# Late half of x in eight loads, square roots a group later, last sums put off, 24 channels summed by TensorE

## The chip, the cores and the metric

The kernel runs on one core of a Trainium2 chip. The metric is the device time of one execution in microseconds (us). The core has five engines that run side by side and wait for each other by semaphores: TensorE (PE, matmuls, with its weight loads as PEld), VectorE (DVE), ScalarE (ACT), GpSimd (POOL) and SyncE (SP), and 16 DMA engines that all queues share.

## The reference, cut to what matters

The input x is (4, 64, 256, 64) in float32: four images, 64 channels, 256 by 64 positions. Everything is float32.

```python
x = x + conv_block(_ln_c(x))        # _ln_c: normalise over the 64 channels at each position
#   conv_block: y = 7x7 depthwise conv (one filter per channel) + bias
#               y = layernorm over channels, scale and shift
#               h = gelu(y @ w1.T + b1);  y = h @ w2.T + b2;  y * ls
t = to_tokens(x)
t = t + ffn(_ln_t(t))               # Wx = t @ W.T, batch-normalised; y_t = sigmoid(Wx_t + y_(t-1) @ V.T)
x = from_tokens(t)
```

The change touches the first half of this: the channel statistics of x (mean and variance over 64 channels), the normalisation, the convolution and the mean and variance over the channels of its result.

## The kernel before, in words

The four images are handled as two pairs. The tensor `field` holds x of both pairs in SBUF (128 partitions; 264 numbers for each channel and pair-half), later the convolution's result in the same place. The program has these stages:

- Load: SyncE loads the first pair in eight pieces of 8 channels (`x_first_in`), four tap matrices, then the first half of the second pair in two loads of 16 channels (`x_in[0]`, `x_in[1]`). The other half of the second pair is loaded by ScalarE from within `keep_conv`, in two loads of 16 channels behind the first four channels of the convolution.
- Statistics of x: ScalarE squares x in pieces of 4 channels (`square_x`, line 646), VectorE adds the squares up (`sum_x2`), and the plain sums are made partly by TensorE with an identity matrix (`add_x`, line 1260) and partly by VectorE (`sum_x`). `ON_TENSOR` says how many channels of each pair go to TensorE. All additions of VectorE are recorded at line 825, those into PSUM with `bank_tw` as output. `variance` (lines 869 to 871) makes the variance, ScalarE's `root` (line 652) the square root, `inverse` (line 875) its reciprocal.
- Normalisation: `norm_x` (lines 884 and 885), 8 channels at a time by VectorE. GpSimd then copies the halo rows of 4 channels at a time (`load_halo`, line 378).
- Convolution: for each channel TensorE runs three products of float32, each recorded as two matmuls: two at line 1284, one at line 1286. Its tap matrix (192 KB) comes through a ring of four buffers, loaded by SyncE (`load_taps`, line 392) as soon as the channel four places earlier is done. The result goes to one of four PSUM banks. ScalarE copies it out twice (`keep_ring`, lines 660 and 663: the value, and its square), and only then may TensorE use the bank again (`conv_kept`).
- Sums of the result: for each group of eight channels `sum_conv` adds squares (and, for the second pair, values) once ScalarE has copied them; `sum_first_conv` adds the values of the first pair later. `total` and `conv_variance` finish a pair, followed by `root` and `inverse`.
- Blocks: 64 blocks of 512 columns: VectorE scales (line 1029), TensorE turns (line 1324), multiplies up (1334) and down (1366), ScalarE applies gelu, and so on. The first block needs the first pair's inverse root. The last four channels of the convolution stand behind the first block's turn on TensorE.
- The recurrence over tokens (lines 1417, 1181 and 781) and the output.

The order on each engine is written out by hand: each engine runs its own list, so an instruction that waits holds back all behind it on the same engine. On VectorE a loop over six groups does: `sum_conv` of the group, two `sum_x2`, `norm_x` of the chunk three further on, and from the third group on a part of `sum_x`. On ScalarE each group of the first pair's first six is: four channels copied, a square of 4 channels of the second pair, four channels copied, a square.

## Time and profile before

| | |
|---|---|
| time, three runs | 757.81, 759.61, 759.91 us (median 759.61) |
| the profiled execution | 757.03 us, of which the span of instructions is 755.1 us |
| TensorE busy | 677.5 us (90% of the span) |
| VectorE busy | 620.8 us (82%) |
| ScalarE busy | 490.6 us (65%) |
| GpSimd busy | 274.5 us (36%) |
| mean granted TensorE clock | 0.963 of full speed |

The page divides the span into 40 equal slices of 18.9 us and gives the busy share of each in tenths (9 is 90% or more):

```profile
PE   6974999779996899999999899999999997799992
DVE  5894599999999587888888788886888878788887
ACT  6532777435663587777777577775777774587882
PEclk9986999979998999999999999999999999899997
DMA  9958777557775313444444444434444445649995
```

The first 14 slices are the statistics, the normalisation and the convolution; from the 15th to about the 33rd the blocks run; the recurrence and the output follow. A digit is an average: a slice with a 9 for VectorE and a 9 for TensorE may still hold a wait that matters.

### The profile page before, as it was taken

What the parts mean: (1) busy time and instruction counts of PE and PEld (TensorE: products, weight loads), DVE (VectorE), ACT (ScalarE), POOL (GpSimd) and SP (SyncE); (2) the same over time, 40 slices, a digit from 0 to 9 for tenths busy, and PEclk for the clock granted to TensorE, in tenths of its full rate; (3) what the DMA queues carried; (4) which work ended last, traced back from release to release, by engine and by line L of the source; (5) the groups of instructions that cost most, each with busy time, mean ns of one, the idle gap of its engine ahead of it and who ended that gap; (6) DMA issues with size and microseconds to landing.
All of it is one profiled execution on the core that took longest, in us unless ns stands there. A gap on an engine that the chain in (4) does not pass through costs nothing.

```text
span 755.1 us, 13012 instructions
## 1 busy us (share of the span) xinstructions
PE 677.5 (90%) x2939; PEld 395.8 (52%) x2939; DVE 620.8 (82%) x1037; ACT 490.6 (65%) x851; POOL 274.5 (36%) x259
## 2 busy tenths in 40 slices
PE   6974999779996899999999899999999997799992
PEld 5863887568885634444444344443344443466661
DVE  5894599999999587888888788886888878788887
ACT  6532777435663587777777577775777774587882
POOL 1651343135342003223223223222232235019995
PEclk9986999979998999999999999999999999899997
DMA  9958777557775313444444444434444445649995
GB/s 372 369 131 280 193 193 183 140 122 193 201 198 132 108 29 98 127 127 149 134 140 143 112 133 146 140 127 126 135 145 140 134 146 181 256 161 339 419 404 202
DMA packets 76366, 136.08 MB, mean 180 GB/s; under 512 B 14736, under 2 KB 49104, under 8 KB 74784
## 3 DMA queue, kind: packets, MB, share of 16 engines
q1 hardware_dynamic: 69152, 121.26, 49.1%
q0 software_dynamic: 6880, 10.01, 5.9%
q10 hardware_dynamic: 288, 4.33, 1.7%
q8 instruction: 13, 0.21, 0.1%
q14 instruction: 33, 0.27, 0.1%
HBM read 92.08 MB, written 33.80 MB: 167 GB/s over the span
## 4 chain that ended last, share of the span: by engine, by line
PE 64%; DVE 26%; issue 4%; DMA 3%; ACT 2%; DVEq 0%; POOL 0%; ACTq 0%; SPq 0%; POOLq 0%
PE bank_h L1334 15%; PE bank_o L1366 15%; PE bank_h L1417 9%; PE bank_tw L1359 8%; DVE arena L825 8%; PE bank_h L1284 4%; DVE bank_tw L825 4%; DVE field L884 4%; PE bank_o L1260 4%; PE bank_y L1324 4%; PE bank_tw L1316 3%; DVE field L885 3%; DMA arena<-in_taps 2%; PE bank_h L1286 2%; DVE bank_h L1181 1%
## 5 line engine op out<-in xcount | busy, mean ns | idle before, releaser
L600 POOL TENSOR_TENSOR arena<-t_var,half 128x8 f32<-128x8 f32 x64 | 105.8, 1652 | 292.4 <-DVE t_var L1045 292.4
L1284 PE MATMUL bank_h<-field,arena 128*128 (+1 forms) x512 | 142.8, 403 | 33.6 <-DMA arena<-in_taps 14.4
L726 ACT ACTIVATE arena<-bank_h,b_all 128x1024 f32<-128x1024 f32 x128 | 136.5, 1131 | 0.0
L1284 PEld LDWEIGHTS bank_h<-field,arena 128*128 128x128 f32 x512 | 100.4, 201 | 57.1 <-issue 35.7
L1334 PE MATMUL bank_h<-y_t,w_c 64*128 64x512 f32 x512 | 128.7, 621 | 1.4 <-ACT arena L726 1.4
L1366 PE MATMUL bank_o<-arena,w_s 128*64 128x512 f32 x512 | 124.0, 605 | 0.3 <-DVE arena L1109 0.3
L378 POOL DMA_DIRECT2D arena<-field x128 | 78.6, 619 | 123.3 <-PE bank_h L1286 102.5
L660 ACT ACTIVATE field<-bank_h,dwb 128x256 f32 (+1 forms) x128 | 60.9, 476 | 82.8 <-PE bank_h L1286 82.5
L1181 DVE SCALAR_TENSOR_TENSOR bank_h<-field,bn,bank_h 128x256 f32<-128x256 f32 (+1 forms) x188 | 76.4, 459 | 13.9 <-PE bank_h L1417 12.1
L1109 DVE SCALAR_TENSOR_TENSOR arena<-bank_o,cols,arena 128x512 f32<-128x512 f32 x64 | 48.1, 751 | 39.3 <-PE bank_o L1366 38.4
L1286 PE MATMUL bank_h<-arena 96*128 96x256 f32 x256 | 79.7, 393 | 0.0
L356 POOL TENSOR_TENSOR arena<-arena,field 128x1024 f32<-128x1024 f32 x30 | 69.5, 2370 | 25.9 <-ACT field L781 25.9
L745 ACT ACTIVATE bank_tw<-bank_tw 128x512 f32<-128x512 f32 x62 | 36.1, 582 | 62.7 <-DVE t_sum L1061 62.6
L1366 PEld LDWEIGHTS bank_o<-arena,w_s 128*64 128x64 f32 x512 | 31.2, 136 | 84.9 <-issue 84.9
L1029 DVE TENSOR_TENSOR arena<-field 128x512 f32 (+1 forms) x64 | 68.5, 1070 | 4.4 <-PE bank_y L1324 4.3
L1359 PE MATMUL bank_tw<-arena,w_diag 128*128 128x512 f32 x118 | 66.3, 644 | 5.0 <-DVE arena L1074 4.7
L1334 PEld LDWEIGHTS bank_h<-y_t,w_c 64*128 64x128 f32 x512 | 44.5, 188 | 43.5 <-issue 43.3
L1417 PE MATMUL bank_h<-field,v_diag 128*128 (+1 forms) x248 | 62.3, 395 | 3.8 <-ACT field L781 2.6
L781 ACT ACTIVATE field<-bank_h,bn 128x256 f32 (+1 forms) x128 | 55.4, 475 | 13.5 <-DVE bank_h L1181 12.9
L739 ACT ACTIVATE arena<-arena 128x512 f32<-128x512 f32 x63 | 39.8, 631 | 34.0 <-DVE arena L1109 33.8
L663 ACT ACTIVATE arena<-bank_h,dwb 128x256 f32 (+1 forms) x128 | 60.2, 471 | 0.0
L1286 PEld LDWEIGHTS bank_h<-arena 96*128 96x128 f32 x256 | 51.2, 200 | 7.8
(138 smaller groups left out, 939.1 us busy)
## 6 DMA issues: line engine op xcount, KB each, us to landing
arena<-in_taps SPq DMA_DIRECT2D x128, 192.0 KB, 2.9
arena<-in_x_blocks SPq DMA_DIRECT2D x64, 256.0 KB, 2.7
t_dram<-arena SPq DMA_DIRECT2D x64, 256.0 KB, 2.9
arena<-t_dram SPq DMA_DIRECT2D x32, 512.0 KB, 6.2
out<-arena SPq DMA_DIRECT2D x32, 512.0 KB, 5.4
arena<-r_dram SPq DMA_DIRECT2D x120, 128.0 KB, 2.9
arena<-field POOLq DMA_DIRECT2D x128, 73.5 KB, 3.2
field<-in_xa SPq DMA_DIRECT2D x8, 1056.0 KB, 12.0
```

Of the source, the lines that this page charges most:

```text
L356: return eng.tensor_tensor(at, at, by_strip[:, strip], ALU.add)
L378: return eng.dma_start(halo[to:to + HALO_F * R_IN, k, :, to_at:to_at + HALO_RUN], slots_of[source:source + HALO_F * R_IN, m, bass.ds(2 * i ...
L600: pool.tensor_tensor(r, t_var[:, (k - 5) % 4, :].rearrange("p (t g) -> p t g", g=2), half[:].rearrange("p (t g) -> p t g", g=2), ALU.pow). ...
L726: nc.scalar.activation(hidden[:, kk % 2, q, :], bank_h[q][:], ACT.Gelu_apprx_tanh, bias=b1_all[:, q:q + 1]).then_inc(gelu_done, 1)
L825: return dve.tensor_tensor(out, a, b, ALU.add)
L1181: last = dve.scalar_tensor_tensor(to, wx, bn[:, 6:7], to, ALU.mult, ALU.add)
L1284: pe.matmul(conv_out[j], tap_ring[:, j, shift * P:(shift + 1) * P], strips[:, m, c, :, :, shift:shift + R_OUT], start=(shift == 0), stop=F ...
L1286: pe.matmul(conv_out[j], tap_ring[0:HALO, j, 2 * P:3 * P], halo_strips[:, group, j, :, :, 0:R_OUT], start=False, stop=True).then_inc(conv_ ...
L1334: last = pe.matmul(bank_h[q][:, g * BLOCK:(g + 1) * BLOCK], w1_c[gp, q * P:(q + 1) * P], y_t[gp, kk, :], start=True, stop=True)
L1359: pe.matmul(bank_w, w_diag[:], t_norm, start=True, stop=True).then_inc(wx_done, 1)
L1366: last = pe.matmul(bank_o[g * C:(g + 1) * C, :], w2_s[:, q, :], hidden[:, kk, q, g * BLOCK:(g + 1) * BLOCK], start=(q == 0), stop=(q == 1))
L1417: pe.matmul(pre[lane], v_diag[:], y, start=True, stop=True).then_inc(vy_done[lane], 1)
```

## The change

It has four parts, and small edits that belong to them.

1. The second half of x of the second pair (channels 32 to 63) is loaded in eight loads of 4 channels, each with a semaphore of its own (`x_late_in`), issued by ScalarE one behind each half group of copies in groups 0 to 3. `second_x` waits for whichever semaphore covers a channel.
2. `ON_TENSOR[1]` is 24, not 16: TensorE sums 24 channels of the second pair, the last eight behind `x_in[1]`; VectorE sums 40 instead of 48, in parts that begin at channels 24, 32, 40 and 52.
3. The root of the second pair's variance of x stands one half group later on ScalarE (behind the first four channels of group 7), and the root of the first pair's convolution variance stands behind group 14 (counted over both pairs) instead of ahead of it. TensorE gets a wait for `var_ready` ahead of the weight products that overwrite `bank_y`.
4. On VectorE the group sums of the second pair's groups 4, 5 and 6 move ahead of the first pair's sums of groups 5 and 6 and 7, and of the root's inverse.

```diff
--- before.py
+++ after.py
@@ -50,7 +50,7 @@
 CHUNK = 8
 BOTH = 2 * SLOT
 
-ON_TENSOR = (C - LOAD, C // 4)
+ON_TENSOR = (C - LOAD, 24)
 QUAD = 4
 GROUP = 8
 GROUPS = C // GROUP
@@ -238,7 +238,8 @@
         x_first_in = [sem(f"x_first_in{k}") for k in range(C // LOAD)]
         halo_zeroed = sem("halo_zeroed")
         halo_in = [sem(f"halo_in{k}") for k in range(HALO_RING)]
-        x_in = [sem(f"x_in{k}") for k in range(C // LATE_LOAD)]
+        x_in = [sem(f"x_in{k}") for k in range(2)]
+        x_late_in = [sem(f"x_late_in{k}") for k in range(HALF // SQUARES)]
         bias_in, weights_in, v_in, zeroed, consts = sem("bias_in"), sem("weights_in"), sem("v_in"), sem("zeroed"), sem("consts")
         taps_in = [sem(f"taps_in{k}") for k in range(TAP_RING)]
         chain, setup_pe = sem("chain"), sem("setup_pe")
@@ -364,6 +365,10 @@
         def by_row(ap):
             return ap.rearrange("p (x t) -> p x t", t=BT)
 
+        def second_x(eng, c):
+
+            eng.wait_ge(x_in[c // LATE_LOAD] if c < HALF else x_late_in[(c - HALF) // SQUARES], 16)
+
         def load_x(eng, m, start, channels, done):
             at = start * BOTH
             eng.dma_start(field[:, m * C * BOTH + at:m * C * BOTH + at + channels * BOTH],
@@ -641,7 +646,10 @@
             def square_x(n):
 
                 m, piece = divmod(n, PIECES)
-                act.wait_ge(x_in[piece // (PIECES // 4)] if m else x_first_in[piece // 2], 16)
+                if m:
+                    second_x(act, piece * SQUARES)
+                else:
+                    act.wait_ge(x_first_in[piece // 2], 16)
                 reused(act, square_summed, n, 4 if n < EARLY_SQUARES + 2 else 2)
                 nc.scalar.activation(square_at(n), flat(inner[:, m, piece * SQUARES:(piece + 1) * SQUARES]),
                                      ACT.Square).then_inc(squared1, 1)
@@ -673,9 +681,9 @@
                 if g_squares(m, g):
                     for i in (0, CONV_RING):
                         keep_ring(m, g, half, i)
-                        if (g, i) == (0, 0):
-                            for k in range(2, C // LATE_LOAD):
-                                load_x(act, 1, k * LATE_LOAD, LATE_LOAD, x_in[k])
+                        late = g * GROUP + i
+                        if late < HALF:
+                            load_x(act, 1, HALF + late, SQUARES, x_late_in[late // SQUARES])
                         square_x(EARLY_SQUARES + 2 * g + i // CONV_RING)
                     return
                 with rolled(act, 0, GROUP, CONV_RING) as i:
@@ -691,9 +699,13 @@
             for g in range(GROUPS):
                 if g == 1:
                     act.wait_ge(square_summed, EARLY_SQUARES)
-                keep_conv(0, g, g % 2)
-                if g == GROUPS - 2:
+                if g == GROUPS - 1:
+                    act.wait_ge(conv_summed, g - 1)
+                    keep_ring(0, g, g % 2, 0)
                     root(1, inverses[1])
+                    keep_ring(0, g, g % 2, CONV_RING)
+                else:
+                    keep_conv(0, g, g % 2)
             for g in range(2):
                 keep_conv(1, g, g % 2)
             with rolled(act, 2, GROUPS - 2, 2) as i:
@@ -707,8 +719,8 @@
                 nc.scalar.activation(by_row(y_t[:, kk % 2, :]), turned(bank_y[:]), ACT.Copy).then_inc(y_t_ready, 1)
 
 
+            keep_conv(1, GROUPS - 2, 0)
             root(2, r_slots[:, 0])
-            keep_conv(1, GROUPS - 2, 0)
             act.wait_ge(conv_summed, NP * GROUPS - 2)
             keep_ring(1, GROUPS - 1, 1, 0)
             keep_y(0, 0)
@@ -827,9 +839,9 @@
             def sum_x(start, end):
 
                 chunks = [flat(inner[:, 1, c:c + SQUARES]) for c in range(start, end, SQUARES)]
-                dve.wait_ge(x_in[(end - 1) // LATE_LOAD], 16)
+                for c in range(start, end, SQUARES):
+                    second_x(dve, c)
                 if start == ON_TENSOR[1]:
-                    dve.wait_ge(x_in[start // LATE_LOAD], 16)
                     link(add(x_chunk, chunks[0], chunks[1]))
                     chunks = chunks[2:]
                 for chunk in chunks:
@@ -977,6 +989,7 @@
             for n in range(PIECES, EARLY_SQUARES):
                 sum_x2(n)
             scale_weights()
+            x_parts = (24, 32, 40, 52, C)
             for g in range(6):
                 sum_conv(0, g)
                 for n in range(EARLY_SQUARES + 2 * g, EARLY_SQUARES + 2 * g + 2):
@@ -984,7 +997,7 @@
                 if g + 3 < GROUPS:
                     norm_x(0, g + 3)
                 if g >= 2:
-                    sum_x(ON_TENSOR[1] + 12 * (g - 2), ON_TENSOR[1] + 12 * (g - 1))
+                    sum_x(x_parts[g - 2], x_parts[g - 1])
             variance(means[1], inverses[1], inverses[1], EPS_CHANNEL, scratch1)
             inverse(1, inverses[1])
             norm_x(1, 0)
@@ -1008,17 +1021,17 @@
             sum_first_conv(4)
             sum_conv(1, 3)
             norm_x(1, 7)
+            sum_conv(1, 4)
             sum_first_conv(5)
-            sum_conv(1, 4)
+            sum_conv(1, 5)
             sum_first_conv(6)
             sum_first_conv(7)
             total(sums[:, 0, :], y_acc)
             conv_variance(0, y_acc[:, 2])
             dve.wait_ge(normed1, NP * C)
             dve.memset(t_r, 0.0).then_inc(r_zeroed, 1)
-            sum_conv(1, 5)
+            sum_conv(1, 6)
             inverse(2, r_slots[:, 0])
-            sum_conv(1, 6)
 
             def scale_y(n, kk):
 
@@ -1287,7 +1300,9 @@
                               start=False, stop=True).then_inc(conv_done, 1)
 
             pe.wait_ge(x_in[0], 16)
-            add_x(1, 0, ON_TENSOR[1], True, True)
+            add_x(1, 0, LATE_LOAD, True, False)
+            pe.wait_ge(x_in[1], 16)
+            add_x(1, LATE_LOAD, ON_TENSOR[1] - LATE_LOAD, False, True)
             pe.wait_ge(halo_zeroed, 1)
             conv(0, 0, 0, True)
             conv(0, TAP_RING, 1)
@@ -1300,6 +1315,7 @@
 
             pe.wait_ge(weights_in, 16 * WEIGHT_DMAS)
             pe.wait_ge(consts, 3)
+            pe.wait_ge(var_ready, 2)
             pe.matmul(bank_y[:, 0:HID], same_g[:], w1_g, start=True, stop=True)
             pe.matmul(bank_y[:, HID:HID + H], same_g[:], wt_8, start=True, stop=True)
             for q in range(2):
```

**ScalarE in group 0 of the first pair.** `field<-in_xa` is a load of x, `bank_h` the convolution's result, `x_in1` the semaphore of the second early load. Before:

```order
L663 ACTIVATE arena<-bank_h,dwb 128x256
L660 ACTIVATE field<-bank_h,dwb 128x2x128 [waits conv_done]
L663 ACTIVATE arena<-bank_h,dwb 128x256
L369 DMA field<-in_xa 128x4224 x2
L646 ACTIVATE arena<-field 128x1056 [waits square_summed,x_in1]
L660 ACTIVATE field<-bank_h,dwb 128x2x128 [waits conv_done]
L663 ACTIVATE arena<-bank_h,dwb 128x256
```

and after:

```order
L671 ACTIVATE arena<-bank_h,dwb 128x256
L374 DMA field<-in_xa 128x1056
L654 ACTIVATE arena<-field 128x1056 [waits square_summed,x_in1]
L668 ACTIVATE field<-bank_h,dwb 128x2x128 [waits conv_done]
L671 ACTIVATE arena<-bank_h,dwb 128x256
L668 ACTIVATE field<-bank_h,dwb 128x2x128 [waits conv_done]
L671 ACTIVATE arena<-bank_h,dwb 128x256
L668 ACTIVATE field<-bank_h,dwb 128x2x128 [waits conv_done]
L671 ACTIVATE arena<-bank_h,dwb 128x256
L668 ACTIVATE field<-bank_h,dwb 128x2x128 [waits conv_done]
L671 ACTIVATE arena<-bank_h,dwb 128x256
L374 DMA field<-in_xa 128x1056
```

One load of 128 x 4224 numbers, issued twice in a row behind channel 3, has become one of 128 x 1056 there and another behind channel 7; six more follow in the same way behind every fourth channel up to 31.

**ScalarE around the second root.** The activation that waits for `var_ready` is `root(2)`, and the rows at line 102 belong to the loops. Before, it stands ahead of the rolled loop that copies group 14:

```order
L102 COMPARE_AND_BRANCH
L102 REGISTER_ALU
L102 COMPARE_AND_BRANCH
L652 ACTIVATE field<-field 128x2x32x4 [waits var_ready]
L102 UNCONDITIONAL_BRANCH [waits conv_summed]
L102 ISA
L660 ISA [waits conv_done]
L660 REGISTER_ALU
L660 ACTIVATE field<-bank_h,dwb 128x2x128
L663 ISA
L663 ACTIVATE arena<-bank_h,dwb 128x256
```

and after, behind that loop:

```order
L668 ISA [waits conv_done]
L668 REGISTER_ALU
L668 ACTIVATE field<-bank_h,dwb 128x2x128
L671 ISA
L671 ACTIVATE arena<-bank_h,dwb 128x256
L102 REGISTER_ALU
L102 COMPARE_AND_BRANCH
L660 ACTIVATE field<-field 128x2x32x4 [waits var_ready]
L668 ACTIVATE field<-bank_h,dwb 128x2x128 [waits conv_done,conv_summed]
L671 ACTIVATE arena<-bank_h,dwb 128x256
```

The root has moved behind the copies of eight channels.

**VectorE from the last normalisation on.** Rows of `bank_tw<-bank_tw` add squares of a group of the second pair; rows of `arena<-arena,field` add values, of either pair; those that wait for `conv_kept` begin a group of the second pair. Before:

```order
L825 TENSOR_TENSOR arena<-arena,field 128x1024
L825 TENSOR_TENSOR arena<-arena,field 128x1024 [waits chain]
L825 TENSOR_TENSOR arena<-arena,field 128x1024 [waits conv_kept,chain]
L825 TENSOR_TENSOR bank_tw<-bank_tw,arena 128x1024
L825 TENSOR_TENSOR arena<-arena,field 128x1024 [waits conv_added]
L825 TENSOR_TENSOR bank_tw<-bank_tw,arena 128x1024
L825 TENSOR_TENSOR arena<-arena,field 128x1024 [waits conv_summed]
L825 TENSOR_TENSOR arena<-arena,field 128x1024 [waits chain] x3
```

and after:

```order
L837 TENSOR_TENSOR arena<-arena,field 128x1024 [waits conv_kept]
L837 TENSOR_TENSOR bank_tw<-bank_tw,arena 128x1024
L837 TENSOR_TENSOR arena<-arena,field 128x1024 [waits conv_added]
L837 TENSOR_TENSOR bank_tw<-bank_tw,arena 128x1024
L837 TENSOR_TENSOR arena<-arena,field 128x1024 [waits conv_summed]
L837 TENSOR_TENSOR arena<-arena,field 128x1024 [waits chain]
L837 TENSOR_TENSOR arena<-arena,field 128x1024 [waits conv_kept,chain]
L837 TENSOR_TENSOR bank_tw<-bank_tw,arena 128x1024
L837 TENSOR_TENSOR arena<-arena,field 128x1024 [waits conv_added]
L837 TENSOR_TENSOR bank_tw<-bank_tw,arena 128x1024
L837 TENSOR_TENSOR arena<-arena,field 128x1024 [waits conv_summed]
L837 TENSOR_TENSOR arena<-arena,field 128x1024 [waits chain] x3
```

Before, the first pair's sums of group 5 came first, and one group of the second pair followed them ahead of the last sums and the reduction (line 933). Now two groups of the second pair stand ahead of it, one of them ahead of the first pair's group 5.

## Rows read from the trace of the kernel before

**Rows 1.** The table of stretches: busy time and instructions, clock, DMA

```profile
0.00:25.00 25.00, 19.23 (x79) 16.23 (x80) 17.14 (x19) 17.14 (x17) 4.24 (x11) 1.00 0.96 387
...
57.00:73.00 16.00, 5.86 (x13) 4.25 (x14) 6.46 (x5) 2.65 (x5) 2.44 (x4) 0.60 0.94 315
...
94.00:125.00 31.00, 30.32 (x137) 25.40 (x137) 29.96 (x21) 22.25 (x47) 14.35 (x24) 1.00 0.73 192
```

**Rows 2.** The timeline of TensorE, 0 to 160 (start, duration, pause before)

```profile
33.10 7.39 PE L1260 MATMUL bank_y<-field,ident 128*128 128x264 f32 x32 [0.52 <-DMA field<-in_xa]
...
45.28 2.05 PE L1284 MATMUL bank_h<-field,arena 128*128 128x256 f32 x4 [4.79 <-DMA arena<-field]
...
50.32 1.03 PE L1284 MATMUL bank_h<-field,arena 128*128 128x256 f32 x4
...
51.62 1.03 PE L1284 MATMUL bank_h<-field,arena 128*128 128x256 f32 x4
...
62.49 2.07 PE L1284 MATMUL bank_h<-field,arena 128*128 128x256 f32 x4 [5.51 <-DMA arena<-in_taps]
...
70.06 2.07 PE L1284 MATMUL bank_h<-field,arena 128*128 x4 [4.65 <-DMA arena<-in_taps]
```

**Rows 3.** The timeline of ScalarE, its issue of the late loads

```profile
53.13 0.43 ACTq L369 DMA_DIRECT2D field<-in_xa  x1
```

**Rows 4.** The chain of waits, in order of time

```profile
54.56 15.26 DMA arena<-in_taps
```

**Rows 5.** The DMA issues (count, KB each, median to landing)

```profile
arena<-in_taps SPq DMA_DIRECT2D x128, 192.0 KB, 2.9
...
field<-in_xa ACTq DMA_DIRECT2D x2, 2112.0 KB, 12.6
```

**Rows 6.** The timeline of VectorE, 50 to 125

```profile
51.58 3.83 DVE L825 TENSOR_TENSOR arena<-arena 128x1056 f32<-128x1056 f32 x3
...
56.21 0.36 DVE L950 TENSOR_TENSOR same_h<-ident 128x64 f32<-128x64 f32 x2
66.33 1.23 DVE L825 TENSOR_TENSOR bank_tw<-arena 128x1024 f32<-128x1024 f32 x1 [9.76 <-ACT arena L663]
...
72.64 2.36 DVE L885 TENSOR_TENSOR field<-field,arena 128x2112 f32<-128x2112 f32 x1
...
83.61 2.50 DVE L825 TENSOR_TENSOR bank_tw<-bank_tw,arena 128x1024 f32<-128x1024 f32 x2 [8.62 <-ACT arena L663]
...
94.27 2.50 DVE L825 TENSOR_TENSOR bank_tw<-bank_tw,arena 128x1024 f32<-128x1024 f32 x2 [0.72 <-ACT arena L663]
...
120.44 2.50 DVE L825 TENSOR_TENSOR bank_tw<-bank_tw,arena 128x1024 f32<-128x1024 f32 x2
```

**Rows 7.** The timeline of TensorE, between the pairs

```profile
148.95 1.93 PE L1284 MATMUL bank_h<-field,arena 128*128 128x256 f32 x4 [4.97 <-ACT arena L663]
...
161.14 2.07 PE L1284 MATMUL bank_h<-field,arena 128*128 x4 [3.94 <-DMA arena<-field]
```

**Rows 8.** The timeline of ScalarE, the second root

```profile
239.38 0.42 ACT L652 ACTIVATE field<-field 128x256 f32<-128x256 f32 x1 [9.16 <-DVE field L939]
```

**Rows 9.** The timeline of TensorE, end of the convolution

```profile
234.88 0.60 PE L1286 MATMUL bank_h<-arena 96*128 96x256 f32 x2
...
240.84 2.07 PE L1284 MATMUL bank_h<-field,arena 128*128 x4 [5.37 <-ACT arena L663]
...
255.35 0.63 PE L1324 MATMUL bank_y<-ident,arena 128*128 128x128 f32 x4 [1.99 <-DVE arena L1029]
255.82 1.03 PE L1284 MATMUL bank_h<-field,arena 128*128 128x256 f32 x4
...
260.58 0.60 PE L1286 MATMUL bank_h<-arena 96*128 96x256 f32 x2
```

**Rows 10.** The timeline of VectorE, last group sums and first block

```profile
249.33 1.23 DVE L825 TENSOR_TENSOR arena<-arena,field 128x1024 f32<-128x1024 f32 x1 [3.44 <-ACT arena L663]
...
254.14 1.07 DVE L1029 TENSOR_TENSOR arena<-field 128x512 f32<-128x512 f32 x1
```

## The prediction

> All times are microseconds. The channels of the first pair of images are called 0 to 63, those of the second pair 64 to 127; a group is eight of them; line numbers are those of the kernel before.
>
> **What bounds the kernel now.** I read the table of stretches first. In 57 to 73 TensorE is busy 5.86 of 16.00 at a granted clock of 0.60, VectorE 6.46, while DMA is at 0.94; in 94 to 125 VectorE is busy 29.96 of 31.00 [rows 1]. So a hole is followed by a long stretch that VectorE bounds. The blocks after the convolution, which TensorE fills, are not touched by the change.
>
> The hole, in the timeline of TensorE: it waits 5.51 for taps before 62.49 (channel 7) and 4.65 before 70.06 (channel 8) [rows 2]. ScalarE issued two loads of 2112 KB, the first at 53.13 [rows 3], and the chain of waits has a taps load of 192 KB in flight for 15.26 from 54.56 [rows 4], where the median of taps is 2.9 [rows 5]. VectorE waits behind it for copies: 9.76, 8.62 and 0.72 before 66.33, 83.61 and 94.27, together 19.10 [rows 6]. From there to 244 its timeline shows no wait of a whole microsecond, so what starts earlier at 94.27 ends earlier at 244.
>
> A second hole stands at the end of the second pair. ScalarE's root (line 652) waits 9.16 for VectorE and holds back the copies queued behind it [rows 8]; TensorE, its four output banks full, waits 5.37 before 240.84 [rows 9]; VectorE then waits 3.44 before 249.33 for the copies of group 14 [rows 10].
>
> **The change part by part.**
>
> *Eight loads of 528 KB for two of 2112 KB.* A load now goes out behind each half group of copies, behind channels 3, 7, 11 and so on to 31. At the 315 GB/s of 57 to 73 [rows 1], an eighth of 4.33 MB drains in 1.7. A taps load is issued when the channel that used its buffer is done, three channels (3.9) before its need: the spacing of channels is 1.30 at full clock (50.32 to 51.62 [rows 2]). It takes 2.9, so about 1.0 is to spare, less SyncE's own share. A small load in its way costs TensorE between nothing and 1.7; I take 0.4, nearest to 1.7 less most of the spare and not met each time: 0.8 a group. ScalarE's issue, 0.43 each [rows 3], hides in its waits for TensorE.
>
> *24 channels summed by TensorE.* Eight more channels are 16 matmuls of 7.39 / 32 = 0.231 [rows 2], 3.7: TensorE ends at 44.2 instead of 40.5, ahead of 45.28, where the halo lets channel 0 go. x_in1 must have landed by 40.5: 8 x 1056, 4 x 192 and 2 x 2112 KB are 13.8 MB, which at 387 GB/s [rows 1] is 35.7. So the sums cost nothing, and beyond 1.1 of lateness each microsecond would push channel 0. They also cut the pause of 4.79. Behind it four matmuls took 2.05 where they take 1.03 at 50.32 [rows 2]: the lower clock level, 1.2 GHz. Channels 0 and 1 took 5.04 for 2.60, 2.4 lost. After a pause of 1.99 the next four take 1.03 [rows 9], so with 1.1 left I expect the full clock and those 2.4 back. VectorE drops two additions (11 to 9) of 1.28 (51.58 is a row of three [rows 6]), one in group 2 and one in group 3.
>
> *The schedule that follows.* Channel 7 ends at 45.28 + 8 x 1.30 = 55.7; ScalarE's square before it waits for VectorE's first addition of row 51.58, to 52.9, so channel 7 is copied at about 57.0. VectorE is free at 56.6 [rows 6] and starts group 0 at 57.1, not 66.33. Group 0 is 8.7 of work (66.33 to 75.0 [rows 6]), so VectorE is ready for group 1 at 65.8, but channel 15 is copied at 57.0 + 10.4 + 0.3 for the loop + 0.8 for loads = 68.5, and channel 23 at 80.0, against 94.27. Groups 2 and 3 took 26.17 (94.27 to 120.44 [rows 6]), less two additions 23.6; with 0.4 of wait for channel 31 they end at 104.0. Channel 39 is copied by 103, so VectorE bounds from there. First gain: 120.44 - 104.0 = **16.4**. Bounds: no cost of loads, 18.5. Full 1.7 for each: channel 31 at 57.0 + 32.1 + 7 x 1.7 = 101.0, group 3 ends 12.5 later, 6.9 gained.
>
> *First root half a group later, and TensorE's new wait.* TensorE stood 4.97 before 148.95 behind this root [rows 7]. Now channels 56 to 59 are copied ahead of it and 60 to 63 can finish. By itself this gains nothing: channel 64 starts at 161.14 [rows 7], set by VectorE's norm and the halo behind it. What is saved becomes idleness before channel 64. Behind the new wait for var_ready stand only four small matmuls of the weights and then channel 64, and it ends with VectorE's variance, some 13 ahead of channel 64. Cost 0; were VectorE not the bound, up to 5 gained.
>
> *Last sums put off, second root one group later.* VectorE's instructions are the same in another order: four additions of group 13 come ahead of the first pair's variance, which moves from 239.3 to about 244.1. Group 13's last channel is done about 6 before 235.5 [rows 9], in time for its new use at about 230.8. Channel 119 ends at 235.5 + 4 x 1.30 = 240.7 and is copied by 242, as no root stands ahead. So VectorE adds group 14 from 244.1 without the 3.44, and scales the first block at 254.14 - 3.4 = 250.7 [rows 10]. What is late next is the clock: channel 123 ends at 235.5 + 8 x 1.4 = 246.7, and the first turn comes at 251.9, a pause of about 5 where it was 1.99. Behind pauses of 3.94 to 5.51 all six rows show 1.93 to 2.07 for four matmuls [rows 2, 7, 9], and two channels lose 2.4. From the turn to the end of channel 127 it was 255.35 to 261.2 [rows 9], 5.8. Now 251.9 + 5.8 + 2.4 = 260.1. Second gain: **1.1**; with the full clock 3.5; were ScalarE late with group 14, 0.
>
> *Sum.* 16.4 + 1.1 = 17.5. The span of 755.1 becomes 737.6, the profiled execution of 757.03, which holds 1.9 around its span, 739.5. The median of the runs is 759.61, 2.6 above the profiled one: 742.1. As the next median may fall nearer to either, I say 741.5.
>
> **The rivals.**
>
> *The loads cost their full drain.* The bytes are the same, only cut up, and the spare of a taps load is small. Against it: a taps load need not meet a small one, and has 1.0 to spare. 6.9 + 1.1 = 8.0, time 751.6; with the spare of 0.7 taken off, 1.0 each, channel 31 is at 96.1 and 13.0 are gained, 746.6. The Trainium skill (DMA: Bandwidth & Descriptors, Issuing engines are not separate DMA queues) speaks against the change here: loads issued by ScalarE and by SyncE run on the same 16 DMA engines and interleave, so another queue shields no taps. By it the eight would cost up to their drain, by the median of 2.9 much less. The 15.26 agrees that the queues share; the small size no run here yet shows.
>
> *No cost, full clock at 252.* For it: the pause of 1.99 kept the clock. Against it: six longer ones lost it. 18.5 + 3.5 = 22.0, time 737.6.
>
> *Slower: a small load stalls TensorE as a large one did.* Place: taps behind ScalarE's loads in groups 0 to 3. The two cost 5.51 + 4.65 + 3.3 of lower clock, 6.7 each. Channel 39 would be copied at 57.0 + 42.8 + 8 x 6.7 = 153.4, 33 behind 120.44: time 791. It decides from about 2.7 each, where 57.0 + 32.1 + 7 x 2.7 + 12.5 reaches 120.44. For it: each stall may take the clock along. Against it: a quarter of the bytes.
>
> *Nothing gained.* Something I count as slack, the halos or ScalarE's copies, holds groups 1 to 3 where they were. Against it: a halo is issued eight channels ahead, and ScalarE waits for TensorE before nearly each channel. Time 759.6.
>
> **How the numbers follow.** Forecast 0.68, own range 738 to 745. Full drain, in either size, 0.17. No cost and full clock 0.10. Slower 0.02. Nothing 0.03. The range 736 to 749 takes in the third and the nearer half of the second. Measurement tells about 0.3% (2.3) from no change. Faster: 0.68 + 0.17 + 0.10 = 0.95; same 0.03; slower 0.02.
>
> **What would show it.** Right: VectorE's wait before group 0 under 1; channel 0's four matmuls at 1.03, with the sums' matmuls running to about 44.2; pauses for taps under 1 each; VectorE's group 2 from about 80 (78 to 84); TensorE idle about 9 before channel 64; no wait of VectorE before group 14; a pause of about 5 before the first turn (line 1324), with slow matmuls behind. Wrong: TensorE waiting over 1.7 for taps; x_in1 later than 40.5; VectorE waiting for copies in groups 4 to 14; the second pair's convolution ending less than 12 earlier than 261.2.

## The result: 0.7% faster, less than a third of the forecast

The changed kernel took 754.68 us (median of 4 runs, 753.13 to 755.21), the kernel before 759.76 in the runs beside it (757.81 to 761.59). The ratio is 0.993, with an interval of 0.9901 to 0.996: faster by 5.1, where 18.1 was forecast. The time lies outside the range of 736 to 749. The profiled execution took 755.18, its span is 753.2; against the 755.1 of before that shows only 1.9 of the 5.1, and the last paragraph of this section says where the other part went.

As in the prediction, times are microseconds and group 0 to 7 are eight channels each of the first pair. Line numbers are those of the changed kernel: L1297 and L1299 are the convolution (1284 and 1286 before), L837 VectorE's additions (825), L671 ScalarE's copies (663), L887 the reciprocal, L1340 the turns (1324), L1042 the scaling of a block (1029).

The table of stretches of the changed kernel (stretch, length, then busy time and instructions of PE, PEld, DVE, ACT and POOL, granted clock, DMA share, GB/s):

```profile
46.00:52.00 6.00, 6.00 (x28) 5.28 (x29) 5.90 (x3) 3.11 (x8) 2.53 (x5) 1.00 0.63 151
52.00:58.00 6.00, 3.27 (x16) 2.46 (x14) 5.14 (x10) 3.52 (x8) 2.44 (x4) 1.00 0.93 240
58.00:73.00 15.00, 12.17 (x46) 9.86 (x47) 8.46 (x5) 7.45 (x16) 4.90 (x8) 0.89 0.79 201
73.00:94.00 21.00, 18.14 (x79) 14.05 (x78) 14.13 (x10) 13.91 (x30) 7.33 (x12) 1.00 0.94 240
94.00:115.00 21.00, 17.09 (x75) 13.45 (x74) 17.50 (x12) 12.75 (x28) 7.33 (x12) 1.00 0.89 214
```

The hole in 57 to 73 [rows 1] is filled: in 58 to 73 TensorE is busy 12.17 of 15. But in 94 to 115, where VectorE worked without a pause before, it is busy 17.50 of 21, and DMA, 0.73 busy before [rows 1], is at 0.89. The hole is not gone, it is spread. TensorE's timeline (start, duration, pause before and what ended it):

```profile
33.13 10.92 PE L1273 MATMUL bank_y<-field,ident 128*128 128x264 f32 x48
...
45.94 1.10 PE L1297 MATMUL bank_h<-field,arena 128*128 128x256 f32 x4 [1.88 <-DMA arena<-field]
...
58.36 2.08 PE L1297 MATMUL bank_h<-field,arena 128*128 128x256 f32 x4 [3.10 <-DMA arena<-in_taps]
...
69.52 1.13 PE L1297 MATMUL bank_h<-field,arena 128*128 x4 [1.61 <-DMA arena<-in_taps]
...
101.10 1.12 PE L1297 MATMUL bank_h<-field,arena 128*128 x4 [1.06 <-DMA arena<-in_taps]
...
110.35 1.13 PE L1297 MATMUL bank_h<-field,arena 128*128 x4 [0.61 <-DMA arena<-in_taps]
...
156.70 2.07 PE L1297 MATMUL bank_h<-field,arena 128*128 x4 [7.65 <-DMA arena<-field]
```

Channel 0 runs at the higher clock level (1.10 for its four matmuls; 2.05 in [rows 2]), as forecast. Then channel 7 waits 3.10 for its taps and falls to the lower level (2.08), and many small pauses follow. The view of the waits sums them over 45 to 125:

```profile
DVE bank_tw L837 <- ACT arena L671: 17.4, 5, 5.0
PE bank_h L1297 <- DMA arena<-in_taps: 11.2, 13, 3.1
PEld bank_h L1297 <- DMA arena<-in_taps: 3.5, 1, 3.5
```

TensorE's matmuls wait 11.2 for taps, in 13 pieces (total, count, longest). (PEld's 3.5 is the same pause ahead of channel 7, seen on the weight loads, and is not added.) The kernel before, in the same stretch:

```profile
PE bank_h L1284 <- DMA arena<-in_taps: 11.1, 4, 5.5
```

So the change took nothing off the sum of these waits; it spread it from 4 pieces over 13, most of them too short to cost the clock. VectorE, one step behind, waits 17.4 for copies, where its three waits of before add up to 19.10 [rows 6]. The chain of waits in 50 to 110 names the loads (start, time in flight):

```profile
51.54 6.78 DMA arena<-in_taps
...
63.08 6.31 DMA arena<-in_taps
...
75.15 4.72 DMA arena<-in_taps
...
84.41 4.58 DMA arena<-in_taps
```

and the DMA issues give the late loads' own size (KB) and median time to landing:

```profile
field<-in_xa ACTq DMA_DIRECT2D x8, 528.0 KB, 4.8
```

Seven taps loads of 4.58 to 6.78 stand on the chain, no longer one of 15.26 [rows 4], but each longer than the 2.9 of the median [rows 5] and than the 3.9 by which it is issued ahead. VectorE's timeline has the result:

```profile
62.20 1.23 DVE L837 TENSOR_TENSOR bank_tw<-arena 128x1024 f32<-128x1024 f32 x1 [4.92 <-ACT arena L671]
...
75.89 2.50 DVE L837 TENSOR_TENSOR bank_tw<-bank_tw,arena 128x1024 f32<-128x1024 f32 x2 [5.01 <-ACT arena L671]
...
89.45 2.50 DVE L837 TENSOR_TENSOR bank_tw<-bank_tw,arena 128x1024 f32<-128x1024 f32 x2 [3.63 <-ACT arena L671]
...
103.64 2.50 DVE L837 TENSOR_TENSOR bank_tw<-bank_tw,arena 128x1024 f32<-128x1024 f32 x2 [3.08 <-ACT arena L671]
...
116.78 2.50 DVE L837 TENSOR_TENSOR bank_tw<-bank_tw,arena 128x1024 f32<-128x1024 f32 x2 [0.74 <-ACT arena L671]
...
246.69 1.07 DVE L1042 TENSOR_TENSOR arena<-field 128x512 f32<-128x512 f32 x1
...
257.89 1.08 DVE L1042 TENSOR_TENSOR arena<-field 128x512 f32<-128x512 f32 x1 [5.51 <-PE bank_y L1340]
```

Group 4 starts at 116.78 instead of 120.44 [rows 6]: a first gain of 3.7 for the 16.4 forecast. The first block is scaled at 246.69 instead of 254.14 [rows 10], 7.4 earlier, so another 3.8 came at the end of the second pair.

What of this reaches the end: the third scaling is at 257.89, in the kernel before at 262.87, 5.0 earlier. From there the same instructions took 495.3 to the end of the span, before 492.2, and in the profiles of the experiments 491.5 to 495.8. That part varies by some 4 from profile to profile, and here before lies near the low end and the changed kernel near the high one; the medians, 5.1 apart, agree with the 5.0. Profiles of one program also differ early in the convolution, by up to 4 (experiment 5), so below the medians decide and a milestone of one profile supports them.

### The profile page after: what moved, and what is told of

Read it like the earlier page. It is cut to its first block, busy times and chain, and to the rows that moved or that the text cites. A ratio compares the mean times of both kernels' runs of the same rounds, so it can differ in the third digit from the quotient of the medians.

```text
span 753.2 us, 13022 instructions
## 1 busy us (share of the span) xinstructions
PE 681.3 (90%) x2955; PEld 397.8 (53%) x2955; DVE 618.3 (82%) x1035; ACT 491.0 (65%) x851; POOL 274.1 (36%) x259
## 3 DMA queue, kind: packets, MB, share of 16 engines
q10 hardware_dynamic: 1152, 4.33, 2.1%
## 4 chain that ended last, share of the span: by engine, by line
PE 64%; DVE 22%; DMA 6%; issue 5%; ACT 1%; POOL 1%; DVEq 0%; ACTq 0%; SPq 0%; POOLq 0%
PE bank_h L1350 15%; PE bank_o L1382 14%; PE bank_h L1433 10%; PE bank_tw L1375 8%; DVE arena L837 7%; DMA arena<-in_taps 5%; PE bank_o L1273 4%; PE bank_y L1340 4%; PE bank_tw L1332 3%; DVE bank_tw L837 3%; PE bank_h L1297 3%; DVE field L896 3%; DVE field L897 2%; PE bank_h L1299 1%; DVE arena L945 1%
## 5 line engine op out<-in xcount | busy, mean ns | idle before, releaser
L1297 PE MATMUL bank_h<-field,arena 128*128 (+1 forms) x512 | 138.8, 394 | 23.5 <-DMA arena<-in_taps 12.6
L1297 PEld LDWEIGHTS bank_h<-field,arena 128*128 128x128 f32 x512 | 97.3, 195 | 47.7 <-issue 30.4
L668 ACT ACTIVATE field<-bank_h,dwb 128x256 f32<-128x256 f32 (+1 forms) x128 | 60.6, 474 | 86.3 <-PE bank_h L1299 85.0
L1122 DVE SCALAR_TENSOR_TENSOR arena<-bank_o,cols,arena 128x512 f32<-128x512 f32 x64 | 48.0, 751 | 42.1 <-PE bank_o L1382 41.6
L1299 PE MATMUL bank_h<-arena 96*128 96x256 f32 x256 | 77.8, 386 | 0.0
L1042 DVE TENSOR_TENSOR arena<-field 128x512 f32 (+1 forms) x64 | 68.4, 1069 | 6.9 <-PE bank_y L1340 6.8
L671 ACT ACTIVATE arena<-bank_h,dwb 128x256 f32<-128x256 f32 (+1 forms) x128 | 59.9, 468 | 0.0
L1433 PEld LDWEIGHTS bank_h<-field,v_diag 128*128 128x128 f32 x248 | 41.9, 188 | 24.1 <-issue 17.2
```

Source lines behind the costliest of these rows:

```text
L1297: pe.matmul(conv_out[j], tap_ring[:, j, shift * P:(shift + 1) * P], strips[:, m, c, :, :, shift:shift + R_OUT], start=(shift == 0), stop=F ...
L1299: pe.matmul(conv_out[j], tap_ring[0:HALO, j, 2 * P:3 * P], halo_strips[:, group, j, :, :, 0:R_OUT], start=False, stop=True).then_inc(conv_ ...
L1433: pe.matmul(pre[lane], v_diag[:], y, start=True, stop=True).then_inc(vy_done[lane], 1)
```

## The experiments

The theory after the first look: the small loads cost much more than 0.4 each, since in that stretch the DMA engines have little time free, and every taps load that meets one arrives after its need. Rivals: the split is good but another part of the change takes it back; the loads' own queue, or their rows of 4224 bytes (four channels), are what holds the taps up; the moment at which they go. Each ratio is to the kernel before in runs on the same chip, with its 95% interval in brackets. The experiments ran in several sets, and the median of before was between 757.5 and 759.8 in them, so a difference of 2 between two medians of different sets may be the sets' own; there the ratios are the better guide. The changed kernel's ratio is 0.993 (0.9901 to 0.996).

**1. The parts apart.** The kernel before with the eight loads alone; the changed kernel with two loads again; the kernel before with the tail's edits alone (second root, order of VectorE); the changed kernel with 16 channels summed by TensorE.

```
eight loads alone:  before, + load_x(act, 1, HALF + late, SQUARES, ...) behind each half group
two loads again:    after,  + for k in range(2): load_x(act, 1, HALF + k * LATE_LOAD, LATE_LOAD, ...) behind channel 3
tail alone:         before, + keep_conv(1, GROUPS - 2, 0) ahead of root(2, ...); sum_conv(1, 4..6) moved up
sixteen channels:   after,  - ON_TENSOR = (C - LOAD, 24)   + ON_TENSOR = (C - LOAD, C // 4)
```

> The kernel before with one edit: the late half of x in eight loads of 528 KB behind channels 3, 7, ... 31. Theory of the prediction (a small load delays taps by at most its drain of 1.7 us, mostly within the spare of 1.0): 13 us faster than before, about 746 us. Theory of capacity (DMA engines have only about a quarter of their time free beside taps and halos, so 4.3 MB cost about the same stall however they are cut; in the changed kernel the waits for taps from channel 7 to 39 add up to some 13 us): within 4 us of before, 756 to 760 us, and waits for taps of 0.4 to 3 us all over channels 7 to 39.

> The changed kernel with one edit undone: two loads of 2112 KB behind channel 3. Theory of the prediction: 13 us slower than the changed kernel, 767 us. Theory of capacity: within 4 us of the changed kernel, 752 to 759 us, as the stall only gathers in one place.

> The kernel before with the second root behind group 14's copies and VectorE's new order of the last sums, nothing else. Theory of the prediction: no wait of VectorE before group 14, the first block's scaling 3.4 us earlier (250.7 instead of 254.1), TensorE idle about 5 us before the first turn with slow matmuls behind, so channel 127 ends only 1.1 us earlier: time 1 us faster than before. Rival (the low clock does not come): 3.5 us faster.

> The changed kernel with TensorE summing 16 channels again. The convolution's first two channels run at the lower clock again (2.4 us) and VectorE has two more additions (2.5 us). As waits for taps pace groups 0 to 3 in the changed kernel, VectorE's additions in groups 2 and 3 are hidden there, and part of the 2.4 us too: 0 to 3 us slower than the changed kernel, 755 to 758 us. If both stood on the path: 5 us slower.

Eight loads alone took 755.85, ratio 0.997 (0.9953 to 0.9987): the split is worth 2.2, no more. With two loads again the changed kernel took 755.76, 0.9963 (0.9944 to 0.9983), slower than with eight by 1 in the medians and by 2.5 in the ratios, which fits the 2.2. The tail alone took 757.77, 0.9978 (0.9952 to 1.0004), 1.7 faster by its ratio, its interval just reaching 1. With sixteen channels it took 753.28, 0.9918 (0.9889 to 0.9947), below the 755 to 758 expected and not slower than the 754.68 with 24. So the split itself is small, and no other part hides a large gain of it. TensorE's timeline with sixteen channels shows where the earlier start went (channels 7 and 8):

```profile
59.87 1.13 PE L1297 MATMUL bank_h<-field,arena 128*128 128x256 f32 x4 [1.33 <-DMA arena<-in_taps]
...
61.28 1.03 PE L1297 MATMUL bank_h<-field,arena 128*128 x4
```

Channel 0 starts there at the lower clock, and channel 7 waits only 1.33 and keeps the full clock; with 24 channels it waits 3.10 and falls. Channel 8 starts at 61.28 and 61.08: the 2.4 of clock won at channel 0 were lost again at channel 7.

The two large loads put into the changed kernel show why they cost about the same. TensorE's timeline there:

```profile
65.04 2.08 PE L1297 MATMUL bank_h<-field,arena 128*128 128x256 f32 x4 [8.97 <-DMA arena<-in_taps]
...
70.96 2.07 PE L1297 MATMUL bank_h<-field,arena 128*128 x4 [2.99 <-DMA arena<-in_taps]
```

11.96 of waiting in two pieces, then 0.6 in two more, against 11.2 in 13.

**2. The loads taken out of the convolution.** All eight issued by SyncE ahead of it, right behind x_in1; or four there and four spread.

```
-                        if late < HALF:
-                            load_x(act, 1, HALF + late, SQUARES, x_late_in[late // SQUARES])
+            for k in range(HALF // SQUARES):
+                load_x(sp, 1, HALF + k * SQUARES, SQUARES, x_late_in[k])
```

> The changed kernel with all eight late loads issued by SyncE right behind the second early load, none by ScalarE. They then drain ahead of the convolution, at about 36 to 50 us, against halos and weights. Theory of capacity: no wait for taps over 1 us from channel 4 on, the first matmul of the convolution 3 to 7 us later than 45.9, VectorE's group 4 at about 107 to 111 us instead of 116.8, time 745 to 750 us. Theory that it is the order of the queues or ScalarE's issue and not the engines' time that matters: the same sign, but the convolution starts at 45.9 and the gain is 11 to 13 us, 742 us. If neither (the taps are late for another reason): waits for taps stay as they are, 754 us or more.

> As the run with all at the front, but four late loads at the front and four by ScalarE, one a group in groups 0 to 3. Theory of capacity: the four in front fit where the DMA engines have time, delaying the first matmul by 0 to 3 us, the other four cost about a third of the waits of the changed kernel (4 us for 13), time 744 to 748 us. Theory of the prediction: 0.4 us for each of four, 741 us.

All at the front took 747.99, 0.988 (0.9858 to 0.9902), the lowest median of all kernels here, though the ratios of experiment 3 are as low. TensorE starts late and then hardly waits; its timeline, and its line of the waits in 45 to 125:

```profile
51.71 2.04 PE L1296 MATMUL bank_h<-field,arena 128*128 128x256 f32 x4 [7.78 <-DVE field L896]
```

```profile
PE bank_h L1296 <- DMA arena<-in_taps: 1.7, 4, 0.7
```

```profile
58.00:73.00 15.00, 14.81 (x68) 12.24 (x67) 7.07 (x5) 11.82 (x25) 6.51 (x11) 1.00 0.72 192
73.00:94.00 21.00, 20.87 (x97) 17.75 (x96) 17.31 (x12) 16.38 (x35) 9.52 (x17) 1.00 0.74 204
```

The last two rows, of its table of stretches, are the key to the case: taps and halos alone keep the DMA engines 0.72 to 0.74 busy while TensorE runs at its full pace. A quarter is free, and the late loads need more than that for a while: with them the share is 0.94 in 73 to 94 (above). An estimate of what that costs: taps and halos of channels 4 to 35, 41.6 at full pace, are about 8.2 MB at the 192 and 204 GB/s of these rows; with 4.33 MB of x that is 12.6 MB, which at the 251 to 262 GB/s of full engines (experiment 3) takes 48 to 50. So at most 6 to 8 of the 11.2 come from lack of DMA time alone (those full engines moved short rows; long ones went faster in experiment 4), and 3 or more do not. Channel 0 is 5.8 later than in the changed kernel (51.71 for 45.94), group 4 of VectorE still 5.6 earlier (111.22 for 116.78). Half and half was a miss (744 to 748 expected): 754.02, 0.9948 (0.9928 to 0.9967). Channel 0 waits till 48.35 at the lower clock, and the four spread loads still cost 9.1 of waits for taps: it pays at both ends.

**3. The same bytes in shorter rows.** Loads of one channel (132 KB, rows of 1056 bytes) or two (264 KB, 2112), still on ScalarE's queue: four in a burst at the moments of the change, two pairs likewise, or one behind each channel.

```
-                            load_x(act, 1, HALF + late, SQUARES, x_late_in[late // SQUARES])
+                            for c in range(SQUARES):
+                                load_x(act, 1, HALF + late + c, 1, x_late_in[late // SQUARES])
```

> The changed kernel with each of the eight loads issued as four loads of one channel, back to back at the same place: the same bytes at the same moment, in rows of 1056 bytes for each partition instead of 4224. If a DMA engine alternates between queues row by row, small rows let the taps through about four times as often and the waits for taps fall below 5 us in sum, time 745 to 748 us. If the whole burst goes ahead of the taps, or the engines' time is what lacks: as the changed kernel or up to 3 us slower, 754 to 758 us.

> Between the changed kernel (rows of 4224 bytes, 754.7) and the run with bursts of one channel (rows of 1056 bytes, 748.6): each of the eight loads as two of two channels back to back, rows of 2112 bytes. If the length of the rows is what the taps wait for, the time lies between, 750 to 753 us, and so do VectorE's group 4 (110 to 117 us) and the waits for taps. If the gain of the small ones came by chance or by issue order, it is outside: 755 or 748.

> The changed kernel with the same bytes cut further: 32 loads of one channel (132 KB), one by ScalarE behind the copy of each channel 0 to 31. Capacity theory (the DMA engines' time is what lacks): as the changed kernel, 752 to 757 us, waits for taps 10 us or more in sum from channel 7 to 39. Theory of single meetings (a taps load waits for the share of the load in its way, and only what goes beyond its spare of about 1 us stalls TensorE): each is in the way for 0.5 us, inside the spare, so the waits for taps sum to under 4 us, VectorE's group 4 starts at 103 to 107 us instead of 116.8, time 741 to 745 us.

One channel in bursts took 748.55, 0.9854 (0.98 to 0.9908); two, 750.16, 0.9882 (0.9843 to 0.992); one behind each channel, 749.1, 0.9863 (0.981 to 0.9915), where 741 to 745 or 752 to 757 had been expected: neither theory had it. Bytes and moments of the first two are those of the change, so from 4224 through 2112 to 1056 bytes a row the time went 754.68, 750.16, 748.55. No run of the change is as low as any of the other two; these two overlap (747.54 to 751.23 and 746.93 to 750.4), so the order of 2112 and 1056 bytes is not shown. The table of stretches of the bursts of one channel:

```profile
58.00:73.00 15.00, 12.96 (x56) 10.49 (x57) 9.69 (x7) 9.01 (x19) 6.10 (x11) 1.00 1.00 251
73.00:94.00 21.00, 17.30 (x78) 14.25 (x77) 17.07 (x11) 14.36 (x30) 8.18 (x14) 1.00 0.99 262
```

The DMA engines are as good as full for 36 us; TensorE waits little less for taps (9.3 against 11.2), but its clock is 1.00 where it was 0.89 in 58 to 73, and the stretch is over sooner, with the copies at 110.24 for group 4. I had expected pauses to vanish. With one-channel bursts the DMA engines stood idle less (share 1.00 for 0.79 in 58 to 73), and channel 7 kept its clock; but neither is the cause by itself, as the bursts of two channels show:

```profile
58.00:73.00 15.00, 13.91 (x52) 11.16 (x51) 8.47 (x5) 8.89 (x18) 4.89 (x8) 0.83 0.82 209
```

There channel 7 lost its clock too (0.83, lower than the change's 0.89), the share was 0.82, and the time was still 4.5 lower. Why shorter rows help is not shown.

**4. One burst, and short rows at the front.** The kernel before with all eight loads of 528 KB behind channel 3; and the changed kernel with 32, 16 or 8 channels ahead of the convolution.

```
one burst:      before, + for k in range(8): load_x(act, 1, HALF + k * SQUARES, SQUARES, ...) behind channel 3
32 at front:    after,  + for c in range(32): load_x(sp, 1, HALF + c, 1, ...)  behind x_in1
half at front:  the same for 16 channels, the others one behind every second channel
8 at front:     two loads of 528 KB there, the others one behind three of every four channels
```

> The kernel before with its two late loads (rows of 16896 bytes for each partition) issued as eight of 528 KB (rows of 4224 bytes), all at the old place behind channel 3. If a DMA engine alternates between the queues row by row, the taps of channels 7 and 8 get through sooner: waits of 1 to 3 us where they were 5.5 and 4.7, though more channels wait; the reciprocal of the second pair starts at 142 to 146 us, not 148.1; time 753 to 757 us. If only the engines' time counts, or the whole burst goes ahead, the two waits stay within 1 us of 5.5 and 4.7 and the time is that of before, 759.

> As the run with all late loads at the front (748.0), but in 32 loads of one channel (rows of 1056 bytes). If small rows let the halos through, the convolution starts at 46 to 49 us instead of 51.7 and its first waits for taps stay under 2 us each: the second pair's reciprocal at 134 to 137 us instead of 138.9, time 743 to 746 us. If not: as that run, or up to 2 us slower by the small rows and SyncE's 32 issues, 747 to 750.

> The changed kernel with the late half in loads of one channel: 16 by SyncE at the front, 16 by ScalarE, one behind every second channel 1 to 31. Half the bytes fall where the DMA engines have time, the other half meets the taps in small rows. Start of the convolution 46 to 48 us, waits for taps 3 to 5 us in sum, reciprocal of the second pair at 133 to 137 us, time 742 to 746 us. If meetings cost by number and not by size: waits of 8 us or more, 748 us.

> The changed kernel with channels 32 to 39 loaded by SyncE at the front (two loads of 528 KB, which drain before the first halo is issued) and the other 24 channels by ScalarE one at a time, in rows of 1056 bytes, behind three of each four channels from 0 to 31. Theory of size in the way plus engines' time: start of the convolution at 46 to 47 us with the full clock, waits for taps 6 to 8 us in sum, time 744 to 748 us, level with or ahead of the best so far (748). If the first loads already delay the halo, the start is at 48 or later and the time 750 or more.

The burst took 754.05, 0.9953 (0.9935 to 0.997), 3.7 faster than the same bytes at the same moment in two loads with rows of 16,896 bytes. Spread over 28 channels the same eight loads had given 2.2 (experiment 1): cutting up was worth something, spreading nothing that shows. 32 small loads at the front were a miss: 754.73, 0.9944 (0.9924 to 0.9963), above the eight larger ones there by 6.7 in the medians and by 5 in the ratios. SyncE's timeline in the two kernels, first with 32 small loads, then with eight larger:

```profile
9.30 45.27 SPq L377 DMA_DIRECT2D field<-in_xa  x34
54.95 2.93 SPq L400 DMA_DIRECT2D arena<-in_taps  x4
```

```profile
13.47 17.40 SPq L374 DMA_DIRECT2D field<-in_xa  x8
```

SyncE was held in issuing x until 54.6, so the taps of channel 4, whose buffer TensorE had freed at 52.7, went out at 54.95 only. They were then in flight for 8.85, and TensorE's next channel, number 4, started at 64.05:

```profile
54.95 8.85 DMA arena<-in_taps
```

```profile
64.05 2.05 PE L1299 MATMUL bank_h<-field,arena 128*128 128x256 f32 x4 [6.67 <-DMA arena<-in_taps]
```

So the late issue is the smaller part of it. The larger is that x was still on its way: the tables of stretches show what the engines moved while full, first with 32 small loads, then with eight larger:

```profile
35.00:46.00 11.00, 9.68 (x44) 7.93 (x42) 10.16 (x8) 4.32 (x5) 6.83 (x12) 1.00 1.00 273
```

```profile
35.00:46.00 11.00, 8.93 (x41) 7.28 (x39) 10.51 (x7) 4.00 (x5) 6.60 (x12) 1.00 1.01 332
```

Half at the front took 750.72 (0.9899, 0.9871 to 0.9928; 742 to 746 expected), 8 channels 748.67 (0.9869, 0.9829 to 0.9908): no better than the bursts of experiment 3.

**5. The first root back where it was.**

```
-                if g == GROUPS - 1:
-                    act.wait_ge(conv_summed, g - 1)
-                    keep_ring(0, g, g % 2, 0)
-                    root(1, inverses[1])
+                keep_conv(0, g, g % 2)
+                if g == GROUPS - 2:
+                    root(1, inverses[1])
```

> The changed kernel with the root of the second pair's variance ahead of the copies of group 7 again, as before. Theory of the prediction: VectorE is the limit there, so the second pair's first channel and all behind it start as in the changed kernel, and the time is the same within 1 us; only TensorE's idleness moves from before the channel 64 (7.7 us) to before channel 60. Rival (TensorE is the limit): up to 4 us slower.

755.11, 0.9959 (0.9937 to 0.998), against 754.68; by the ratios 2.2 slower, with intervals that overlap. TensorE waits 2.37 before 149.23 again and 4.89 before channel 64 instead of 7.65. From the reciprocal of the second pair's root of x (148.39, in the changed kernel 144.44) to the scaling of the first block it is 102.28, in the changed kernel 102.25: behind it the move changed nothing. Up to channel 56 the two programs are the same, yet group 4 starts at 120.72 in one profile and at 116.78 in the other: that is how far a milestone of a single profile can be trusted here.

**6. Queue or moment.** The 528 KB loads on SyncE's queue, each ahead of the taps of every fourth channel; then the same moments on ScalarE's queue; then one channel on SyncE's queue ahead of each channel's taps; last, two loads at the front with bursts of one channel behind.

```
taps' queue:      sp.wait_ge(conv_done, c - TAP_RING + 1); load_x(sp, 1, HALF + c - SQUARES, SQUARES, ...); load_taps(c, ...)
behind channel 0: in the copy of each channel, + if c % SQUARES == 0: load_x(act, 1, HALF + c, SQUARES, ...)
```

> The changed kernel with the same eight loads of 528 KB issued by SyncE in its own queue, each right ahead of the taps of channels 4, 8, ... 32, none by ScalarE. If the queues share an engine row by row, one's own queue is worse: the taps behind the load wait for all of it, 2 us or more a load, waits for taps above the 14.7 of the changed kernel, time 756 to 765 us. If only the engines' time counts, no matter which queue: as the changed kernel, 753 to 756 us.

> The changed kernel, its eight loads of 528 KB still on ScalarE's queue, but each issued behind the copy of channels 0, 4, 8 and so on to 28 in place of 3, 7, 11 and so on to 31: the moments at which the version with the loads on the taps' queue issues them. If the moment is what made that version 751.05, this one gives 750 to 752, with VectorE's group 4 at 113 to 114. If it is the queue (the order behind which the taps stand), this one gives 754 to 756, with group 4 at 116 to 121.

> The changed kernel with the late half in 32 loads of one channel (132 KB, rows of 1056 bytes), issued by SyncE right ahead of each channel's taps, on the taps' own queue. If row length and queue are two separate causes (rows of 1056 bytes gave 748.55 against 754.68 on ScalarE's queue, the taps' queue with rows of 4224 bytes 751.05), both together give less than 748: 745 to 748, group 4 of VectorE before 110. If both only do the same thing, keeping a taps load from standing behind long rows, they don't add up: 748 to 751, group 4 at 110 to 113. If the taps must wait for the whole 132 KB ahead of them on one queue, every channel waits a little: over 751, with TensorE waiting for taps over 12.

> The changed kernel with two of the eight loads (1.06 MB) on SyncE's queue behind x_in1, and the other 24 channels in loads of one channel, four behind each of channels 3, 7 and so on to 23. If what is left of the waits comes from the bytes that fall into the convolution, a quarter fewer of them give 747 to 748.5, against 748.55 with all in bursts. If the start of the convolution pays for what is put ahead, as four at the front did (channel 0 at 48.35), 749 to 751.

On the taps' queue it took 751.05, 0.9911 (0.9875 to 0.9946), which was not what I expected (753 to 756 or 756 to 765); with the same moments on ScalarE's queue 751.0, 0.9895 (0.9858 to 0.9931). So the queue is not it. Loads behind channels 0, 4 and so on to 28 cost 3.7 less in the medians than behind 3, 7 and so on to 31, whichever queue they take; in the ratios it is 1.4 and 2.7, and the intervals overlap that of the change, so the size of this effect is not settled. The trace of the version on ScalarE's queue has the waits for taps at 9.5 and a chain of the same kind:

```profile
46.94 4.92 DMA arena<-in_taps
53.82 5.88 DMA arena<-in_taps
```

The first load now meets taps from 46.94, and its stretch 46 to 52 has a DMA share of 0.72 where the changed kernel has 0.63. Short rows on the taps' queue took 748.64, 0.9884 (0.9864 to 0.9904), and the last version 749.23, 0.9892 (0.9853 to 0.9931): queue, moment and row length do not add up, and no combination goes below 748.5. A page of the Trainium skill (DMA: Bandwidth & Descriptors, Queues, rings and completion order) has each DMA engine go round between the queues it has work for, a packet at a time. By it taps on a queue of their own would pass ahead of the rest of a long load, and behind that load on one queue they would not; 751.05 and 751.0 show no difference of that kind here.

## Why the prediction was wrong, point by point

- **A small load costs 0.4: this step failed.** It was the term of 0.8 a group. The channels of groups 1, 2 and 3 end at 74.98, 88.55 and 102.67 in the changed kernel (counted in TensorE's timeline, channel 7 at 61.29), so a group took 13.69, 13.57 and 14.12 where eight channels at 1.30 are 10.4: 3.4 for two loads, 1.7 each (1.5 against the groups without late loads, below). That is about the full drain that the prediction worked out as its upper bound (4.33 MB / 8 at 315 GB/s). The 1.0 to spare was no spare. It was read from a median of 2.9 over 128 taps loads, most of which meet no x; and DMA engines already 0.72 busy without x have too little time left for both (experiment 2: at most 6 to 8 of the 11.2, an estimate). Shorter rows give part of the rest back (experiments 3 and 4); why, stays open. Without late loads (experiment 2) a group takes 10.4 to 11.1.
- **The first load.** Not in the sum at all: channel 7 ends at 61.29 instead of 55.7, 5.6 late, of which 0.7 is the later start of channel 0, 3.1 its wait, and most of the rest the lower clock behind it. This is the condition that the prediction named as making it wrong (TensorE waiting over 1.7 for taps).
- **First gain 16.4:** 3.7 measured. The rival with full drain had 6.9 here, and with 751.6 it came nearest of the cases. Its time was 3.1 too low: it charged the first load 1.7 like the others, where channel 7 ended 5.6 late. It had 0.17; the DMA share of [rows 1], 0.73 in 94 to 125 without any x, spoke for giving it more, and the forecast did not weigh it. The Trainium skill's rule beside it (DMA: Bandwidth & Descriptors, Issuing engines are not separate DMA queues), that loads of ScalarE and SyncE interleave on the same engines, agrees with the 1.7 a load and with experiment 6.
- **24 channels on TensorE for nothing, with 2.4 of clock and 2.5 of additions back:** the steps happened. x_in1 was in time, the sums ended at 44.05 (44.2 forecast), channel 0 came at 45.94 at full clock. But their worth was not seen: without them the kernel was no slower (753.28 for 754.68). The 2.4 went at channel 7 (experiment 1), and what VectorE is relieved of ends in waits for taps. Whether the early start would pay with the loads out of the way, no run has tried.
- **First root and the new wait, 0:** borne out as far as experiment 5 can tell (0.4 in the medians, 2.2 in the ratios, within the noise). TensorE waits 7.65 before channel 64; about 9 was said.
- **Second gain 1.1:** right in its steps. VectorE has no wait before group 14; the first block's scaling moves by 3.8 beyond the first gain (3.4 forecast). TensorE's timeline at the turns:

```profile
247.91 1.09 PE L1340 MATMUL bank_y<-ident,arena 128*128 128x128 f32 x4 [7.54 <-DVE arena L1042]
248.78 1.91 PE L1297 MATMUL bank_h<-field,arena 128*128 128x256 f32 x4
...
255.60 0.60 PE L1299 MATMUL bank_h<-arena 96*128 96x256 f32 x2
```

  The pause is longer than the 5 forecast, as channel 123 was done earlier than I had it. The price is as forecast: from the turn to the end of channel 127 8.3 (5.8 + 2.4 = 8.2 forecast), since four matmuls take 1.91. Channel 127 ends 5.0 earlier than the 261.2 of before; less the first gain that leaves 1.3. The tail alone gave 1.7 by its ratio.
- **Sum:** 3.7 + 1.3 = 5.0 for 17.5; the medians say 5.1. The 3.7 rests on single profiles; that of the eight loads alone, with group 4 at 116.52, agrees with it.

**What stays open.** Whether loads three channels earlier are really better (3.7 in the medians, 1.4 to 2.7 in the ratios) and why, and how much of the effect of short rows is of the same kind. At the change's moments 1056 bytes instead of 4224 are worth 6.1, on the taps' queue, with one load a channel against one every fourth, only 2.4. The clock lost at channel 7 is not the answer, since the bursts of two channels lost it as well (experiment 3), and less idle time of the DMA engines fits the bursts of one channel but not those of two.

## What to carry to other kernels

Before a load is cut up and spread over a stretch, read the DMA share of that stretch *without* it: at 0.73 the free quarter is what it gets, and what it needs beyond that is paid by the transfers with a deadline. In pieces of 528 KB the waits only changed their places (11.1 and 11.2 in sum). Moving the bytes to a place ahead of the convolution removed them (1.7, at the price of a later start, 747.99), and rows of 1056 bytes made them a little cheaper (9.3 and no lost clock, 748.55); both together did not work (754.73). A median of a transfer's time over a whole kernel says nothing of its time beside another one: bound the spare by the busiest stretch.

## What the runs showed of the hardware

- Rows of a load matter to the transfers beside it: 528 KB as 128 rows of 4224 bytes or as 512 of 1056, at the same moments, made 754.68 and 748.55, though the short rows take more time of the DMA engines (2.4% against 2.1% of 16 engines' span). Where the engines were full anyway, in 35 to 46 ahead of the convolution, the kernel with the short rows moved 273 GB/s and the one with the long 332.
- The engine that issues can be held for long: SyncE needed until 54.6 to issue 34 loads of x, and what stood behind them, the taps, waited some 2 with it.
- Which queue the loads took made no difference (751.05 and 751.0).
- A pause can cost twice: behind each pause of 2.99 and more up to the first blocks the next four matmuls ran wholly or mostly at the lower clock level (3.10: 2.08; 2.99: 2.07). Behind shorter ones the length of the last pause alone did not decide: 1.88, 2.13 and 2.64 were followed by 1.10 to 1.14, but 1.21, 1.84 and 2.57 by 2.07 (sixteen channels on TensorE; bursts of two channels; half of the loads at the front), and 1.99, soon after a stretch at the lower clock, by 1.75 (one burst).
